# Two transformer blocks around two dynamic convolutions: order of the first block's projections, statistics of the norms, attention output

## The edit

In the first block, TensorE's order behind the projection was: transposes of y, key, value, MLP output. It becomes value, MLP output, transposes of y, key; the wait for the transposed and copied norm output moves to the head of value. The last block keeps its order there, key, value, MLP output. On VectorE, in the first block, the value copies come before the writing into the image, and the sum that makes y (`finish`) comes behind the second norm. In both blocks the statistics of the first norm for quad k + 3 are taken at the end of the middle part of step k, where they stood at the head of step k + 1 as part of `norm_stats`; the mean is worked out from the even mean and the difference of the halves, with one operation fewer; and the attention output of a quad is one operation over all its tiles, where it was one for each tile. ScalarE's and GpSimd's lists are as before.

```diff
--- before.py
+++ after.py
@@ -374,8 +374,8 @@
     if from_image:
         halo_done = sem("halo_done")
         x_cut, x_taken, x_copied = sem("x_cut"), sem("x_taken"), sem("x_copied")
-    stats_done, sums_done, mean_done, var_done, rstd_done = (
-        sem(s) for s in ("stats_done", "sums_done", "mean_done", "var_done", "rstd_done"))
+    first_stats_done, second_stats_done, sums_done, mean_done, var_done, rstd_done = (
+        sem(s) for s in ("first_stats_done", "second_stats_done", "sums_done", "mean_done", "var_done", "rstd_done"))
     xn1_done = sem("xn1_done")
     xn1_t_done, xn1_t_copied = sem("xn1_t_done"), sem("xn1_t_copied")
     q_done, q_copied = sem("q_done"), sem("q_copied")
@@ -479,6 +479,9 @@
                       start=True, stop=True).then_inc(q_done, 1)
 
         def value(j):
+            pe.wait_ge(xn1_t_copied, j + 1)
+            if j == 0 and not from_image:
+                pe.wait_ge(weights.folded, 1)
             if j > 2:
                 pe.wait_ge(gelu_done, 3 * (j - 2))
             elif j > 0:
@@ -589,16 +592,19 @@
             if k == -1:
                 before.wait_for_units(pe, GROUP + 1)
                 before.wait_for_sums(pe, 4)
-            if placed and to_image and k <= QUADS:
-                take_y(k - 3)
+            if after and from_image:
+                key(k + 1)
             if after:
-                key(k + 1)
                 value(k + 1)
             if k == QUADS + 1 and to_image:
                 take_y(k - 3)
                 later.front_on_pe(pe, banks[4], 0)
             if earlier:
                 mlp_out(k - 2)
+            if placed and to_image and k <= QUADS:
+                take_y(k - 3)
+            if after and not from_image:
+                key(k + 1)
             if k == QUADS + 1 and to_image:
                 later.relu_on_pe(pe, banks[6], 1)
             if k == QUADS + 2 and to_image:
@@ -857,22 +863,34 @@
 
     @block.vector
     def _(dve):
-        def norm_stats(k):
+        def first_stats(j):
+
+            wait_for_x(j)
+            for t in range(shape.tiles(j)):
+                last = dve.bn_stats(stats[:, 0, t, :], tokens_of(j)[:, t, :])
+            last.then_inc(first_stats_done, 1)
+
+        def second_stats(j):
+
+            add_attention(j)
+            dve.wait_ge(x1_done, j + 1)
+            for t in range(shape.tiles(j)):
+                last = dve.bn_stats(stats[:, 1, t, :], tokens_of(j)[:, t, :])
+            last.then_inc(second_stats_done, 1)
+
+        def norm_moments(k):
 
             for norm, j in norms_at(k):
                 if norm == 1:
-                    add_attention(j)
-                    dve.wait_ge(x1_done, j + 1)
+                    second_stats(j)
+                    dve.wait_ge(second_stats_done, j + 1)
                 else:
-                    wait_for_x(j)
-                for t in range(shape.tiles(j)):
-                    last = dve.bn_stats(stats[:, norm, t, :], tokens_of(j)[:, t, :])
-            last.then_inc(stats_done, 1)
-            dve.wait_ge(stats_done, k + 3)
+                    dve.wait_ge(first_stats_done, j + 1)
+                    if j > 0:
+                        dve.wait_ge(xn1_done, j)
             for norms, n in norms_in_one(k):
                 even, odd = stats[:, norms, 0:n, 1], stats[:, norms, 0:n, 4]
                 dve.tensor_tensor(moments[:, 0, norms, 0:n], even, odd, ALU.subtract)
-                dve.tensor_tensor(moments[:, 2, norms, 0:n], even, odd, ALU.add)
                 last = dve.scalar_tensor_tensor(moments[:, 1, norms, 0:n], stats[:, norms, 0:n, 2], C * LN_EPS,
                                                 stats[:, norms, 0:n, 5], ALU.add, ALU.add)
             last.then_inc(sums_done, 1)
@@ -880,7 +898,8 @@
             for norms, n in norms_in_one(k):
                 dve.scalar_tensor_tensor(moments[:, 4, norms, 0:n], moments[:, 0, norms, 0:n], 0.25,
                                          moments[:, 0, norms, 0:n], ALU.mult, ALU.mult)
-                last = dve.tensor_scalar(moments[:, 3, norms, 0:n], moments[:, 2, norms, 0:n], 0.5, None, ALU.mult)
+                last = dve.scalar_tensor_tensor(moments[:, 3, norms, 0:n], moments[:, 0, norms, 0:n], -0.5,
+                                                stats[:, norms, 0:n, 1], ALU.mult, ALU.add)
             last.then_inc(mean_done, 1)
             dve.wait_ge(mean_done, k + 3)
             for norms, n in norms_in_one(k):
@@ -913,9 +932,6 @@
                 dve.wait_ge(x_copied, j + 1)
             elif j in [first for first, _ in LOADS]:
                 dve.wait_ge(x_loaded[[first for first, _ in LOADS].index(j)], DMA)
-            if j > 0:
-
-                dve.wait_ge(xn1_done, j)
 
         def v_copy(j):
             n = shape.tiles(j)
@@ -946,11 +962,10 @@
             dve.wait_ge(av_done, SLOTS * (j + 1))
             dve.reciprocal(inv_sum[:, 0:n, :], out_ps[:, 0:n, :, HEAD_DIM]).then_inc(inv_done, 1)
             dve.wait_ge(inv_done, j + 1)
-            for t in range(n):
-                last = dve.tensor_tensor(att[:, t, :].rearrange("p (h d) -> p h d", h=HEADS),
-                                         out_ps[:, t, :, 0:HEAD_DIM],
-                                         inv_sum[:, t, :].unsqueeze(2).to_broadcast([P, HEADS, HEAD_DIM]), ALU.mult)
-            last.then_inc(att_done, 1)
+            dve.tensor_tensor(att[:, 0:n, :].rearrange("p t (h d) -> p (t h) d", h=HEADS),
+                              out_ps[:, 0:n, :, 0:HEAD_DIM].rearrange("p t h d -> p (t h) d"),
+                              inv_sum[:, 0:n, :].rearrange("p t h -> p (t h)").unsqueeze(2)
+                              .to_broadcast([P, n * HEADS, HEAD_DIM]), ALU.mult).then_inc(att_done, 1)
 
         def add_attention(j):
             dve.wait_ge(proj_done, j + 1)
@@ -989,25 +1004,27 @@
                     add_bias(k, s)
                     find_max(k, s)
             if norms_at(k) and (k > -2 or from_image):
-                norm_stats(k)
+                norm_moments(k)
             if k == -2:
                 before.add(dve, 0)
             if k == -1:
                 before.add(dve, 1)
             if from_image and k + 2 in range(EARLY):
                 normalise1(k + 2)
+            if after:
+                v_copy(k + 1)
             if placed and to_image:
                 place_y(k - 3)
-            if after:
-                v_copy(k + 1)
-            if earlier and k < QUADS:
+            if earlier and k < QUADS and from_image:
                 finish(k - 2)
             if prev:
                 normalise2(k - 1)
-            if earlier and k >= QUADS:
+            if earlier and (k >= QUADS or not from_image):
                 finish(k - 2)
             if ahead and from_image:
                 copy_x(k + 3)
+            if ahead and (k > -3 or from_image):
+                first_stats(k + 3)
             if k == MASKS_AT:
                 later.add_masks(dve, banks[6])
             if here:
@@ -1027,7 +1044,8 @@
 
         if not from_image:
             buffers.pad_ones(dve)
-            norm_stats(-2)
+            first_stats(0)
+            norm_moments(-2)
             buffers.pad_zeros(dve)
             buffers.pad_sums(dve)
             weights.fold1(dve, banks[0])
```

## The program it belongs to

```python
def block(x):
    xn = win(layernorm(x) * gamma1 + beta1)
    q, k, v = split(xn @ qkv_w + qkv_b)               # 6 heads of 16
    attn = softmax(q * scale @ k.T + rel_bias + mask)
    x1 = x + unwin((attn @ v) @ proj_w + proj_b)
    h = layernorm(x1) * gamma2 + beta2
    return x1 + gelu(h @ mlp_w1 + mlp_b1) @ mlp_w2 + mlp_b2

x = block_8x8(x); x = dyn_conv(x); x = dyn_conv(x); x = block_7x7(x)
```

## Baseline

| what | value |
|---|---|
| time, median of 3 runs | 473.24 us (472.82 to 473.93) |
| span of the profiled execution, slowest core | 470.6 us (468.6 to 470.6 over the cores; for this execution only the span is given) |
| mean granted TensorE clock by core | 0.993 to 1.000 |
| busy: TensorE matmul, VectorE, ScalarE, GpSimd | 445.8, 355.3, 311.1, 286.6 us |
| chain that ended last | TensorE 73%, VectorE 11%, GpSimd 5%, the rest 11% |
| TensorE busy in 58 to 156 us (steady steps of the first block) | 14.00 us of every 14.00 |
| TensorE busy in 20 to 32, 32 to 44, 170 to 184, 184 to 198 us | 10.42, 10.31, 13.21, 12.90 us |
| TensorE busy in 268 to 282, 282 to 296, 450 to 470 us (ends of the last block) | 12.53, 12.24, 15.46 us |

### Profiler output for the unedited kernel

One profiled execution on the slowest core, in us unless ns is written; L12 is line 12 of the kernel. 1 busy time (PEld: TensorE's weight loads), 2 busy tenths in 40 slices (PEclk: granted clock), 3 DMA queues, 4 the chain that ended last, 5 costly groups with the idle time before them and its releaser, 6 DMA issues.

```text
span 470.6 us, 15721 instructions; the slowest of 8 cores (468.6 to 470.6 us)
## 1 busy us (share of the span) xinstructions
PE 445.8 (95%) x6459; PEld 315.7 (67%) x6459; DVE 355.3 (75%) x1254; ACT 311.1 (66%) x540; POOL 286.6 (61%) x413
## 2 busy tenths in 40 slices
PE   6789999999999999899999988999999999999996
PEld 4366777676777676554253456888777888877874
DVE  7878777977788976423736999888888888888762
ACT  1367778787768777563352457777777777777771
POOL 5568688855657442145095469777777777766331
PEclk9999999999999999999999999999999999999999
DMA  6414700000000000044061000000000000000000
GB/s 132 144 14 108 163 8 1 3 2 3 1 3 3 1 3 1 2 102 114 10 170 39 1 3 1 16 15 16 14 15 16 14 16 15 16 14 17 14 14 26
DMA packets 15322, 14.93 MB, mean 32 GB/s; under 512 B 10160, under 2 KB 14036, under 8 KB 14932
## 3 DMA queue, kind: packets, MB, share of 16 engines
q1 hardware_dynamic: 11884, 11.08, 9.4%
q0 software_dynamic: 1536, 2.50, 2.1%
q10 hardware_dynamic: 1832, 0.37, 0.5%
HBM read 6.38 MB, written 2.41 MB: 19 GB/s over the span
## 4 chain that ended last, share of the span: by engine, by line
PE 73%; DVE 11%; POOL 5%; SPq 4%; issue 3%; DMA 2%; ACT 2%; POOLq 0%; ACTq 0%; DVEq 0%
PE bank L570 14%; PE bank L580 11%; PE bank L523 7%; PE bank L513 6%; PE bank L426 6%; PE bank L500 5%; PE bank L544 4%; PE bank L488 4%; PE bank L478 4%; SPq L1496 4%; PE bank L471 4%; PE bank L1597 3%; PE bank L535 2%; DMA first_x_all<-x 2%; POOL last_rstd L779 1%
## 5 line engine op out<-in xcount | busy, mean ns | idle before, releaser
L787 POOL TENSOR_TENSOR first_prob<-first_prob,first_row_max 128x512 f32<-128x512 f32 (+1 forms) x39 | 38.6, 992 | 36.6 <-DVE first_row_max L941 36.3
L787 POOL TENSOR_TENSOR last_prob<-last_prob,last_row_max 128x392 f32<-128x392 f32 x48 | 40.6, 850 | 22.3 <-DVE last_row_max L941 22.3
L779 POOL TENSOR_TENSOR last_rstd<-last_moments,minus_half 98x8 f32<-98x8 f32 (+1 forms) x19 | 27.7, 1456 | 36.9 <-DVE last_moments L887 36.9
L779 POOL TENSOR_TENSOR first_rstd<-first_moments,minus_half 128x8 f32<-128x8 f32 (+2 forms) x17 | 22.2, 1308 | 33.8 <-DVE first_moments L887 33.8
L570 PE MATMUL bank<-last_xn_t,last_w 128*128 128x392 f32 x96 | 41.0, 516 | 1.2 <-ACT last_xn_t L680 1.2
L810 POOL TENSOR_SCALAR last_xn<-last_x_all,last_moments,last_rstd 98x96 f32<-98x96 f32 x56 | 39.8, 718 | 1.5
L1706 POOL DMA_DIRECT2D conv_down<-conv_front x48 | 23.8, 504 | 26.6 <-ACT conv_front L1217 26.3
L570 PE MATMUL bank<-first_xn_t,first_w 128*128 128x512 f32 (+1 forms) x78 | 38.7, 586 | 1.1 <-ACT first_xn_t L680 0.7
L580 PE MATMUL bank<-last_w,last_hid_t 128*98 128x96 f32 x384 | 36.9, 253 | 0.0
L580 PEld LDWEIGHTS bank<-last_w,last_hid_t 128*98 128x98 f32 x384 | 34.6, 167 | 1.8 <-issue 0.2
L680 ACT ACTIVATE last_prob_t<-bank 128x392 f32<-128x392 f32 x48 | 22.2, 503 | 19.5 <-PE bank L513 19.5
(11 more groups left out here) (227 smaller groups left out, 1161.3 us busy)
## 6 DMA issues: line engine op xcount, KB each, us to landing
conv_down<-conv_front SPq DMA_DIRECT2D x48, 50.8 KB, 2.4
conv_down<-conv_front POOLq DMA_DIRECT2D x48, 50.8 KB, 2.2
conv_w_hyper<-L_Wh SPq DMA_DIRECT2D x2, 1188.0 KB, 11.3
y<-last_y SPq DMA_DIRECT2D x16, 147.0 KB
first_x_all<-x SPq DMA_DIRECT2D x1, 1392.0 KB, 7.8
first_x_all<-x SPq DMA_DIRECT2D x1, 768.0 KB, 7.8
first_w<-L_w ACTq DMA_DIRECT2D x2, 144.0 KB
last_w<-L_w SPq DMA_DIRECT2D x2, 144.0 KB
```

The source lines that it names most:

```text
L779: last = pool.tensor_tensor(rstd[:, norms, 0:n], moments[:, 5, norms, 0:n], minus_half[0:TOKENS, norms, 0:n], ALU.pow)
L787: pool.tensor_tensor(logits, logits, row_max[:, s, 0:2 * n].unsqueeze(2).to_broadcast([P, 2 * n, N]), ALU.subtract).then_inc(sub_done, 1)
```

## A guess before measuring

TensorE was taken to bound the first block's steady steps, about 14.1 us each, so the reorder decides through ScalarE. 473.2 + 6 (steady steps) - 2 (ramps) = 477.2 us, 8 times in 10 between 471.2 and 480.0.

## Timing with the edit

Change in run time: +1.6%.

The changed kernel took 481.21 us (median; 480.22 to 481.22 over the runs compared) against 473.59 us before: ratio 1.0162, 95% interval 1.0141 to 1.0184, 7.6 us slower. The direction was forecast, the size was not: 477.2 us was predicted, 480.0 us at the most. Executions in which a whole die ran at a lower granted clock (527.98 us for one of the changed kernel) are left out of the ratios and ranges.

The account below looks back on a forecast made before the run.

Parts of the forecast that it names:

- key last holds up the exponentials: First block's steady steps: key ends 2.79 us later, exponentials queue behind key copies, TensorE stalls about 0.7 us a step: plus 6.
- the ramps at minus 2: Starts and ends of both blocks: statistics moved ahead take 0.73 us off before each norm, other VectorE savings tenths: minus 2.
- The prediction's way to a faster kernel: First block's steady steps: ScalarE's idle time keeps exponentials ahead of TensorE, only the ramps count: 471.2 us; faster given 0.19.

## Afterwards

### Why the prediction was right in direction and too small

The changed kernel took 481.2 us, 7.6 more than before, where 477.2 was predicted.

**The main cause is the new order on TensorE.** With the old order put back and all else of the change kept, the kernel took 476.5 us: 4.7 us go with the order in the times. Compared among cores with the same mean clock of 0.996, the order costs 7.7 us (475.9 against 468.2). What VectorE's changes left over against the kernel before, 2.6 us, the prediction had as a gain.

**Right: key last holds up the exponentials.** The prediction said that key would end 2.8 us later, that ScalarE's key copies would follow it, that two exponentials would queue behind them, and that TensorE would stall some 0.5 us there and 0.7 us a step in all, 6 us together. The trace shows TensorE waiting 0.57 us for the exponential in each step, 0.71 us a step from quad 2 to quad 9 on every core (99.10 us before, 104.08 after), and 5.5 us up to quad 10. Moving the key copies behind the exponentials, with TensorE's new order kept, brought the same stretch to 100.28 us, so it is that queue. Moving only the transposes of y back left it at 105.01 us, so their late place is not what lengthens the steps.

**Wrong: the ramps at minus 2.** The prediction took the starts and ends of both blocks together as a gain of 2 us, because VectorE's work there gets shorter. They were a loss of about 2 us: 7.6 less the 5.5 of the steady steps. Slowest core against slowest core, the spans differ by 8.5 us: 0.4 are there at the projection of quad 2, 5.5 come up to that of quad 10, 1.6 up to the last projection (a fall of the clock), 1.1 up to the convolution, and none behind it, where the slowest core before had lost 0.9 us against the median of its cores.

The gain at the start of the first block is not shown. Quad 2's projection starts 0.9 us earlier in the median of the cores, but TensorE's clock fell at 20 to 30 us on seven cores before and on three after, and with TensorE's old order and all of VectorE's changes quad 1 started as before and quad 2 later (60.7 against 58.4 us). What VectorE's changes did gain lies at the end of the first block: with the old order kept, 34.7 us against 35.7 from quad 9's projection to the last. Three things were not seen:

- The end of the first block got longer. There VectorE's write into the image waits for the transposes of y, which now stand behind the MLP output. The second norm of the last quad stands behind that write in VectorE's list, and TensorE waits 1.21 us for it: 3.26 us became 4.39 from the last projection to the convolution. A step earlier TensorE's last score transposes wait 0.85 us for the bank that the write empties. With key alone moved back it stayed at 4.39, with the transposes of y alone moved back it was 3.27.
- The start of the last block got longer. The statistics taken ahead stand there in front of the first scores, and TensorE's wait there grew from 1.1 to 1.8 us; from the first matmul of the convolution to the end the median core took 272.8 us before and 273.7 after. With TensorE's old order kept, putting these statistics back took the time from 476.5 to 475.0 us.
- TensorE's granted clock was taken as constant. Behind TensorE's waits in the ramps the clock fell to 1.2 GHz on some of the cores, and one such fall costs 1.7 us (9.62 against 11.30 us for the same stretch of two cores). With the whole change the falls did not become more: the mean clock of all cores is 0.994 before and after. But they came at other places: at 194 to 202 us on three cores, one of them the slowest, where before one core fell, at 188 to 194 us. The slowest core counts, so it is enough that one core of eight has a fall more. With TensorE's old order put back, the cores at a mean clock of 0.996 were 1.4 us shorter than before, which is near the predicted gain, and the kernel was 2.6 us slower all the same, with a mean clock of 0.9905.

**The prediction's way to a faster kernel did not come about.** It was that ScalarE's idle time would absorb the late key. The idle time is there, 2.53 us a step, but it lies ahead of the key copies, and the list is in order: what would fill it stands behind them.

**The parts of the change need each other.** With TensorE's new order alone, and VectorE as before, the kernel took 502.5 us: the second norm slid under GpSimd's clearing of two buffers and took 4.6 and 4.5 us instead of 1.1 in two steps, with TensorE waiting and its clock falling. The prediction had VectorE's changes as a gain of 2 us in the ramps; in company with TensorE's new order they save some 21 us (502.5 against 481.2). That the clearing is what stretches the norm is read from the overlap of the two; no run moved the clearing.

**Open.** About 1 us is left with the old order and the last block's statistics back (475.0 against 474.0 us). It goes along with a wait of TensorE from about 54 us on, whose end no semaphore in the profile explains (1.5 to 2.2 us on the cores whose clock then fell). The kernel before has that wait on five cores too, of 0.3 to 1.5 us and without a fall behind it; after the whole change one core has it, of 0.7 us. On the slowest core of three kernels it ends 1.5 to 1.6 us behind the end of a 16 KB transfer on an instruction queue (55.66 behind 54.20 us before, 55.63 behind 54.13 with the old order put back, 57.10 behind 55.51 with the statistics back as well), so it may be a wait for instructions; no run separated it. With the old order put back, the spans of the slowest cores also explain only 1.7 of the 2.4 us by which the average time grew (474.0 against 472.3); the rest lies outside the spans. Nor did a run show why a wait of the same length is followed by a fall on some cores and not on others.

### What to carry to other kernels

When an engine at its limit gets a new order with the same work, follow the first consumer of each piece that moves back: it sits in another engine's list, and what stands behind it there moves as well, idle time ahead of it or not. Price the ramps by their own chain, step by step, and not by the work that was taken out of them: an operation moved ahead into steady idle time stands on the path at a start or an end. With eight cores and the slowest one counting, a longer TensorE wait in a ramp costs itself and, here, the chance of a fall of the clock (behind the last block's wait of 1.1 us no core fell, behind that of 1.8 us one to six of eight did, by the kernel); look at the granted clock of every core before a small difference is put down to the code.

### What was not expected of the hardware

- One fall of TensorE's clock in this kernel costs 1.7 us on the core that has it. The kernel with TensorE's old order and VectorE's changes had a shorter path (468.2 against 469.6 us at equal clock) and more falls (mean clock 0.9905 against 0.994), and measured 0.5% slower.
- A group of four VectorE operations of 1.08 us together took 4.61 us when GpSimd's memsets of 2.90 and 0.77 us ran at the same time.
